# Step 1's attention product in high and low halves, and a folded query weight, in a four-layer graph kernel

**Trace summary.** How to read it: one execution, slowest core, us unless ns; L and a number is a source line. 1 busy time by engine, 2 the same in 40 slices (tenths; PEclk the granted TensorE clock), 3 DMA queues, 4 the chain that set the end, 5 groups by cost and what they waited for, 6 DMA issues and landing times.

```text
span 825.2 us, 8122 instructions
## 1 busy us (share of the span) xinstructions
PE 704.2 (85%) x2750; PEld 461.1 (56%) x2750; DVE 550.3 (67%) x1204; ACT 396.1 (48%) x623; POOL 21.5 (3%) x40
## 2 busy tenths in 40 slices
PE   3999989999977699998899399999992298874897
PEld 2746654578835348883544144444441277663697
DVE  6413439534457874003898998889997789978763
ACT  4481259400345514432889987840007578852000
POOL 1200000020000000000000000000003000000000
PEclk9999989999998799999999789999996599996899
DMA  8400000000000000000000100000002000000001
GB/s 322 164 1 0 18 9 1 0 26 23 29 17 0 0 2 1 1 1 0 1 0 0 46 0 0 1 0 1 1 0 80 1 0 1 1 0 1 0 17 53
DMA packets 13976, 16.94 MB, mean 21 GB/s; under 512 B 3962, under 2 KB 12578, under 8 KB 13932
## 3 DMA queue, kind: packets, MB, share of 16 engines
q1 hardware_dynamic: 13244, 16.00, 5.7%
q10 hardware_dynamic: 688, 0.39, 0.2%
HBM read 13.62 MB, written 2.77 MB: 20 GB/s over the span
## 4 chain that ended last, share of the span: by engine, by line
PE 59%; DVE 25%; ACT 12%; issue 3%; DMA 1%; DVEq 0%; ACTq 0%
PE ps L451 47%; ACT waste L938 4%; PE ps L778 4%; DVE xres L1598 3%; ACT waste L940 3%; PE ps L640 2%; DVE probs L1270 2%; DVE cand L1464 2%; PE ps L785 2%; PE ps L487 2%; DVE xres L1600 2%; DVE probs L1601 2%; DVE bn L1096 1%; DVE cand L1260 1%; DVE xres L1459 1%
## 5 line engine op out<-in xcount | busy, mean ns | idle before, releaser
L451 PE MATMUL ps<-h,gT 128*128 128x256 f32 (+3 forms) x484 | 112.7, 390 | 0.1
L1299 DVE SCALAR_TENSOR_TENSOR xres<-probs,stat 128x1354 f32<-128x1354 f32 x72 | 112.3, 1624 | 0.0
L451 PE MATMUL ps<-adjT,h 128*128 128x512 f32 (+3 forms) x264 | 104.2, 554 | 5.8 <-ACT probs L919 4.0
L451 PE MATMUL ps<-wide,adjT 128*128 128x512 f32 (+3 forms) x242 | 106.4, 595 | 0.0
L451 PEld LDWEIGHTS ps<-h,gT 128*128 128x128 f32 (+3 forms) x484 | 91.8, 193 | 15.0 <-ACT gT L981 0.4
L451 PEld LDWEIGHTS ps<-adjT,h 128*128 128x128 f32 (+1 forms) x264 | 50.4, 193 | 55.9 <-issue 42.0
L451 PEld LDWEIGHTS ps<-wide,adjT 128*128 128x128 f32 (+3 forms) x242 | 45.5, 188 | 59.9 <-issue 59.9
L938 ACT ACTIVATE waste<-probs,stat 128x1354 bf16<-128x1354 f32 (+1 forms) x38 | 54.2, 1425 | 32.5 <-DVE stat L1295 31.5
L640 PE MATMUL ps<-ident,probs 128*128 128x128 f32 (+3 forms) x242 | 32.8, 290 | 29.8 <-DVE stat L1603 28.8
L451 PE MATMUL ps<-wb,hT 128*128 128x256 f32 (+5 forms) x176 | 46.2, 422 | 10.5 <-DVE hT L1118 9.6
L451 PE MATMUL ps<-wb,y 128*128 128x512 f32 (+1 forms) x88 | 41.7, 616 | 15.1 <-ACT wide L1006 13.5
(11 more groups left out here) (243 smaller groups left out, 1084.9 us busy)
## 6 DMA issues: line engine op xcount, KB each, us to landing
probs<-in_adj SPq DMA_DIRECT2D x10, 677.0 KB, 15.3
wb<-in_L_gnn_U SPq DMA_DIRECT2D x6, 256.0 KB, 2.8
x_rows<-xres SPq DMA_DIRECT2D x10, 128.0 KB
wide<-x_rows SPq DMA_DIRECT2D x1, 1280.0 KB
out_rows<-xres SPq DMA_DIRECT2D x10, 128.0 KB
xres<-in_x SPq DMA_DIRECT2D x2, 512.0 KB, 5.5
probs<-in_adj SPq DMA_DIRECT2D x1, 391.4 KB
wb<-in_L_gnn_weight ACTq DMA_DIRECT2D x1, 256.0 KB, 4.4
```

The source lines that it names most:

```text
L451: last = pe.matmul(dst, lhsT, rhs, start=(k == 0), stop=(k == len(pairs) - 1))
L1299: V.scalar_tensor_tensor(dumps[t % 2], probs[:, t, :], limit[:, t:t + 1], probs[:, t, :], ALU.is_ge, ALU.mult, accum_out=S["mass"][:, t:t ...
```

**Old kernel.**

| what | value |
|---|---|
| time, median of 3 runs | 828.37 us (826.17 to 828.52) |
| the profiled execution | 827.02 us |
| its span | 825.2 us |
| mean granted TensorE clock | 0.937 |
| busy: TensorE matmuls | 704.2 us (85%) |
| busy: VectorE | 550.3 us (67%) |
| busy: ScalarE | 396.1 us (48%) |
| busy: GpSimd | 21.5 us (3%) |

**Computes.**

```python
def _adj_from_feats(Xa, W1, W2, W3):
    Q = Xa @ W1
    K = Xa @ W3
    logits = Q @ W2 @ K.T / TAU
    ...                                  # keep the top 0.9 of each row's mass
    return jax.nn.softmax(masked, axis=1)
...
for s in range(STEPS):
    A = _adj_from_feats(Xa, W1, W2, W3)
    Xf = Rf @ Xf
    Xb = Rb @ Xb
    Xa = A @ Xa
    Z = Z + (Xf @ U1[s] + Xb @ U2[s] + Xa @ U3[s])
```

**Modification.** The feature tile is split by GpSimd into a high half in the short format (fp32r) and the rest, also in the short format. For the first step, ScalarE copies the transposed weights into a short-format tile, VectorE subtracts that from PSUM into a low tile, and TensorE sums high x high, high x low and low x high. The ring of PSUM banks is freed by VectorE's subtraction in this step. The weight W1 W2 (twice side by side) is formed once, during layer 2's attention product, and the queries of both steps are projected by it; the product by W2 and the copy of the unfolded queries go. The PSUM banks of queries and keys change, and TensorE's wait for the last mixing of layer 2 moves behind the first two projections.

```diff
-        Q_BANKS, K_BANKS = (0, 1, 6), (2, 3, 7)
+        Q_BANKS, K_BANKS = (4, 6, 2), (5, 7, 3)
...
+            pool.wait_ge(xa_made, NT)
+            for t in range(NT):
+                r = rows(t)
+                pool.wait_ge(h_ready, 2 * NT + t + 1)
+                ch.link(nc.gpsimd.tensor_copy(h_high[0:r, t, :], h[0:r, t, :]))
+                ch.tell(nc.gpsimd.tensor_tensor(h_low[0:r, t, :], h[0:r, t, :], h_high[0:r, t, :], ALU.subtract),
+                        h_split)
...
+                if it == 1:
+                    pe.wait_ge(l2_in, 16 * 5)
+                    pe.wait_ge(xb_taken, NT)
+                    for c in range(C):
+                        last = pe.transpose(bank(6, A, P, c * P), w13[:, c, 0:A], ident[:])
+                    last.then_inc(w1_turned, 1)
+                if it == 3:
+                    pe.wait_ge(w1T_ready, 1)
+                    for c in range(C):
+                        last = product(bank(7, P, 2 * A, 2 * A * c), [(w1T[:, c, :], w2s[:])])
+                    last.then_inc(w12_made, 1)
...
-                for w, b in ((w13[:, :, 0:A], Q_BANKS[g]), (w13[:, :, A:3 * A], K_BANKS[g])):
+                for w, b in ((w12, Q_BANKS[g]), (w13[:, :, A:3 * A], K_BANKS[g])):
...
             def logits(step):
-                for k, (s, n) in enumerate(SLICES):
-                    pe.wait_ge(qk_taken, 9 * step + 2 * k + 1)
-                    product(bank(Q_BANKS[k], 2 * A, n), [(w2s[:], qT[:, s:s + n])]).then_inc(qk_made, 1)
-                pe.wait_ge(qk_taken, 9 * step + 9)
+                pe.wait_ge(qk_taken, 6 * step + 6)
...
-                        pe.wait_ge(pT_ready, job - 4)
+                        pe.wait_ge(pT_ready if step else pT_low_ready, job - 4)
...
-                    product(bank(out_bank(m), r, D), [(pT[0:rows(jt), m % 2, jt, 0:r], h[0:rows(jt), jt, :])
-                                                      for jt in range(NT)]).then_inc(ax_made, 1)
+                    if step:
+                        pairs = [(pT[0:rows(jt), m % 2, jt, 0:r], h[0:rows(jt), jt, :]) for jt in range(NT)]
+                    else:
+                        pe.wait_ge(pT_low_ready, 3 * m + 3)
+                        pe.wait_ge(h_split, NT)
+                        pairs = []
+                        for jt in range(NT):
+                            high, low = (w[0:rows(jt), m % 2, jt, 0:r] for w in (pT_high, pT_low))
+                            vh, vl = (v[0:rows(jt), jt, :] for v in (h_high, h_low))
+                            pairs += [(high, vh), (high, vl), (low, vh)]
+                    product(bank(out_bank(m), r, D), pairs).then_inc(ax_made, 1)
...
-            pe.wait_ge(mix_ready, NT)
-            pe.wait_ge(l2_in, 16 * 5)
+            pe.wait_ge(w12_ready, 1)
             turn_rows(2, 1)
             pe.wait_ge(hT_ready, 14)
             project(0)
             pe.wait_ge(hT_ready, 16)
             project(1)
+            pe.wait_ge(mix_ready, NT)
             turn_rows(2, 2)
...
             def project_out(step):
                 for k, (s, n) in enumerate(SLICES):
-                    dve.wait_ge(qk_made, 9 * step + 2 * k + 1)
-                    ch.tell(V.tensor_copy(qT[:, s:s + n], ps[0:A, Q_BANKS[k], 0:n]), qk_taken)
-
-                    dve.wait_ge(high_ready, 6 * step + k + 1)
+                    low = qw_parts[A:P, s:s + n]
+                    dve.wait_ge(high_ready, 6 * step + 2 * k + 1)
+                    ch.tell(V.tensor_tensor(low, ps[A:P, Q_BANKS[k], 0:n], low, ALU.subtract), qk_taken)
+                    dve.wait_ge(high_ready, 6 * step + 2 * k + 2)
                     ch.tell(V.tensor_tensor(k_low[:, s:s + n], ps[:, K_BANKS[k], 0:n], k_high[:, s:s + n],
                                             ALU.subtract), qk_taken)
...
-            for t in range(NT):
-                keep_few(t)
+            def weights_low(t):
+
+                r = rows(t)
+                for g, group in enumerate(GROUPS):
+                    job = 3 * t + g
+                    dve.wait_ge(pT_ready, job + 1)
+                    b = job % 5
+                    full = [jt for jt in group if rows(jt) == P]
+                    k = len(full)
+                    some = slice(group[0], group[0] + k)
+                    src = ps[:, b, 0:k * P].rearrange("p (q n) -> p q n", n=P)[:, :, 0:r]
+                    ins = V.tensor_tensor(pT_low[:, t % 2, some, 0:r], src, pT_high[:, t % 2, some, 0:r], ALU.subtract)
...
+                    ch.tell(ins, pT_low_ready)
+
+            for t in range(NT + 2):
+                if t < NT:
+                    keep_few(t)
+                if t >= 2:
+                    weights_low(t - 2)
```

More of the change, by code:

```diff
@@ L98, in gnn_stack @@
         w2s = sb("w2s", [A, 2 * A])
+        w12 = sb("w12", [P, C, 2 * A])
         ident = sb("ident", [P, P])
@@ L126, in gnn_stack @@
         dumps = (masked, scratch[:, N:2 * N], gT[:, 0:N])
-        qT = scratch[0:A, 0:N]
+        w1T = gT[0:A, N:N + C * P].rearrange("p (c n) -> p c n", c=C)
         other = (waste, scratch[:, N:N + N // 2].bitcast(BF16))
@@ L153, in gnn_stack @@
         pT = gT[:].rearrange("p (s t n) -> p s t n", s=2, t=NT)
+        pT_high = gT_parts[:].rearrange("p (s t n) -> p s t n", s=2, t=NT)
+        pT_low = scratch_parts[:].rearrange("p (s t n) -> p s t n", s=2, t=NT)
+        h_high = wide_parts[:, 0:NT * D].rearrange("p (t n) -> p t n", t=NT)
+        h_low = wide_parts[:, NT * D:2 * NT * D].rearrange("p (t n) -> p t n", t=NT)
         wsaT = yflat[:, 0:C * D].rearrange("p (c n) -> p c n", c=C)
@@ L226, in gnn_stack @@
         x2_ready = sem("x2_ready")
+        w1_turned = sem("w1_turned")
+        w1T_ready = sem("w1T_ready")
+        w12_made = sem("w12_made")
+        w12_ready = sem("w12_ready")
         qk_made = sem("qk_made")
@@ L245, in gnn_stack @@
         pT_ready = sem("pT_ready")
+        pT_low_ready = sem("pT_low_ready")
+        h_split = sem("h_split")
         ax_made = sem("ax_made")
@@ L310, in turn_bank @@
         def turn_bank(k, g, c):
-            return 4 + 2 * ((g + (k == 1)) % 2) + c
+            return c if k == 2 and g == 2 else 4 + 2 * ((g + (k == 1)) % 2) + c
         def turned_so_far(groups):
@@ L598, in _ @@
                 product(bank(it % 4, rows(it), D + 1), adj_pairs(it, hh1, lhs=probs, n=D + 1)).then_inc(xa_made, 1)
+                if it == 1:
[9 more added lines that the diff above has]
+                    last.then_inc(w12_made, 1)
                 if it == 7:
-                    pe.wait_ge(xb_taken, NT)
                     turn_rows(2, 0)
@@ L906, in softmax_rows @@
                 for k, (s, n) in enumerate(SLICES):
-                    act.wait_ge(qk_made, 9 * step + 2 * k + 2)
+                    act.wait_ge(qk_made, 6 * step + 2 * k + 1)
+                    ch.tell(nc.scalar.copy(qw_parts[:, s:s + n], ps[:, Q_BANKS[k], 0:n]), high_ready)
+                    act.wait_ge(qk_made, 6 * step + 2 * k + 2)
                     ch.tell(nc.scalar.copy(k_high[:, s:s + n], ps[:, K_BANKS[k], 0:n]), high_ready)
-                for k, (s, n) in enumerate(SLICES):
-                    act.wait_ge(qk_made, 9 * step + 6 + k + 1)
-                    ch.tell(nc.scalar.copy(qw_parts[:, s:s + n], ps[:, Q_BANKS[k], 0:n]), high_ready)
                 for t in range(NT):
@@ L974, in turned_weights @@
                     src = ps[:, b, 0:k * P].rearrange("p (q n) -> p q n", n=P)[:, :, 0:r]
-                    ins = nc.scalar.copy(pT[:, m % 2, group[0]:group[0] + k, 0:r], src)
+                    dst = pT if step else pT_high
+                    ins = nc.scalar.copy(dst[:, m % 2, group[0]:group[0] + k, 0:r], src)
                     if k == len(group):
@@ L980, in turned_weights @@
                         jt = group[-1]
-                        ch.tell(nc.scalar.copy(pT[0:rows(jt), m % 2, jt, 0:r],
+                        ch.tell(nc.scalar.copy(dst[0:rows(jt), m % 2, jt, 0:r],
                                                ps[0:rows(jt), b, k * P:k * P + r]), pT_ready)
@@ L1226, in _ @@
             for t in range(NT + 1):
+                if t == 3:
+                    dve.wait_ge(w1_turned, 1)
+                    ch.tell(V.tensor_copy(w1T, ps[0:A, 6, 0:C * P].rearrange("p (c n) -> p c n", c=C)), w1T_ready)
+                if t == 5:
+                    dve.wait_ge(w12_made, 1)
+                    ch.tell(V.tensor_copy(w12[:], ps[:, 7, 0:C * 2 * A].rearrange("p (c n) -> p c n", c=C)), w12_ready)
                 if t < NT:
@@ L1624, in _ @@
             settle_few()
-            for t in range(NT):
-                keep_few(t)
+            def weights_low(t):
[9 more added lines that the diff above has]
+                    ins = V.tensor_tensor(pT_low[:, t % 2, some, 0:r], src, pT_high[:, t % 2, some, 0:r], ALU.subtract)
+                    if k < len(group):
+                        ch.link(ins)
+                        jt = group[-1]
+                        q = rows(jt)
```

(4 more changed lines are left out.)

**Estimate beforehand.** TensorE was taken to bound the first step's transposes and masked products, with VectorE's new work hidden. The terms -9.2 + 0.7 - 5.4 + 1.1 + 0.5 summed to -12.3 us, giving 816.0 us, range 811.5 to 821.0.

**Effect.** Run time went down by 1.6%.

The changed kernel takes 813.81 us (median of 4 runs, 813.09 to 814.92), the one before, run beside it, 827.59 us (826.17 to 828.52). The ratio is 0.9836, with a 95% interval of 0.9815 to 0.9857: 13.8 us, or 1.6%, faster. The profiled execution after has a span of 811.7 us at a mean granted clock of 0.943.

A forecast was written before the change was run, and what follows sets the result against it.

The forecast's parts named there:

- The 33 products: First step's masked product: 33 short-format products take 3.91 us a tile against 4.75, saving 9.2 us over eleven tiles.
- VectorE's masking and low halves: First step's masked product: VectorE's 4.1 us a tile hides under TensorE's new period of 5.3 us.
- The rival: Masked product: transpose, cast, subtraction and product don't overlap; period 9.2 us, costing 33 us, near 856 us; slower: chance 0.04.
- The first product: Start of the first step's masked product: it also awaits the low halves, 0.7 us more.
- Making the folded weight: In a TensorE-bound stage: two transposes and two 128-column pairs of products cost about 1.1 us.
- GpSimd's split: Splitting the features is off the path, but may disturb VectorE by 0.5 us.
- The folded queries: Each logits stage loses three products and the casts behind them: 2.7 us per step, 5.4 in all.
- the end has the same shape: First step's (step 0's) logits stage: its end resembles the other step's, so the fold wins 2.7 us there too.

**Why the prediction was right, and where two of its terms were off.**

The kernel was forecast at 816.0 us (811.5 to 821.0), 12.3 us faster, and measured 813.81, 13.8 us faster. The main cause of that outcome is the rate of TensorE in the first step's masked product: 33 short-format products of 256 columns take 3.9 us a tile, the eleven plain ones took 4.75, and the stretch of eleven tiles fell from 66.74 to 57.30 us. With the halves alone, the queries left unfolded, the stretch was 57.29 us and the kernel took 817.67 us against 826.97.

- The 33 products were forecast at 3.91 us a tile, from products of the same format and width in layer 3, which saves 9.2 us. Measured 3.9 us and 9.44 us. The Trainium skill, in "FP8 and Floating Point Precision", section "TensorE Precision Notes", says that a full 32-bit product takes four passes through the array, one for each pairing of halves. This trace comes near it without meeting it: three pairings made by hand in place of four took 0.82 of the time, where the pass count alone would give 0.75.
- VectorE's masking and low halves were forecast to hide at 4.1 us under a period of 5.3. Measured: period 5.33 us; with 22 of the 33 products left out, the period fell to 4.10 us, all VectorE. The rival, that transpose, cast, subtraction and product of a tile would run one after another at 9.2 us a tile, did not come about.
- The first product was forecast to start 0.7 us later, as it also awaits the low halves. From the end of the early neighbour sums (TensorE's products with the adjacency matrix, just ahead of the masked ones) to the first product it took 4.74 us in place of 3.71, 1.0 us more; with the halves alone also 4.74, with the folded queries alone 3.72. By luck this was covered in this pair of traces by the neighbour sums, which ran 1.06 us shorter (20.87 against 21.93 us), at a mean clock of 0.92 where it was 0.87.
- Making the folded weight was forecast at 1.1 us; measured 1.06.
- GpSimd's split was forecast to disturb VectorE by 0.5 us. From the transposes inside the attention product to the second projection it took 23.79 us with the split and 23.43 without it: 0.36 us.
- The folded queries were forecast to win 2.7 us in each step. In the second step they won 3.63: removing the short detour of products and copies, plus a term that was not in the sum. Query weights of 64 columns used to alternate with key weights of 128, and the folded ones have 128. In the kernel before, widening the query weight alone took the stretch from 14.16 to 13.33 us, 0.83 of the missing 0.93 us.
- The step that was clearly wrong is that in the first step "the end has the same shape" and wins 2.7 us. It won 1.09 us without GpSimd's split, and 0.75 with it. The moved wait let TensorE run the first projection early and then sit idle for 4.25 us; the granted clock behind that was 0.51, the lower of its two levels (1.2 in place of 2.4 GHz), and the second projection, which lies on the path, took 5.38 us in place of 3.84. With the wait put back alone it took 3.70 us at clock 1.00, and the stretch to the logits fell by 1.67 us more, so that the change wins 2.42 us there, GpSimd's 0.36 already paid. Of the 1.67 us, 1.15 were lost again before the first masked product, as the neighbour sums in between took 21.89 us at clock 0.87, in the changed kernel 20.87 at 0.92. The Trainium skill, in "TensorE: Matmul & The Clock Gate", section "What's actually happening", describes a gate that lets through half of the clock's pulses after idling; this trace agrees, with 0.51.

Measured on the two traces, the span fell by 13.5 us, 1.2 us more than the sum of 12.3. The first step's logits brought 1.45 us less than forecast (0.75 in place of 2.2, GpSimd's 0.5 included). Against that stand 0.93 us more in the second step's logits, 0.24 more in the masked products, 0.76 in the stretch ahead of them, where the better clock covered the late start, and 1.31 us ahead of the changed region, in layer 2. There, nothing was changed, but the clock came back sooner behind an idle time of 3.2 us (0.65 before, 1.00 after, from 108 to 112 us). Between the second step's logits and the end, 0.63 us were lost. Neither of the last two was traced to a cause. The gain in layer 2 also showed with the halves alone and with the fold alone (60.38 and 60.56 us from the first neighbour sums to the layer's next projections, 61.82 before), and hardly at all with only the query weight widened (61.64); whether that is chance or follows from the new program was not tried. The stretch from the second step's logits to the end, with the same instructions, took from 434.23 to 436.64 us in the kernels of the experiments, so 0.63 us there says little.

That the total came this close is in part luck. The 1.45 us missing from the first step's logits were made good by gains that the forecast did not have: 0.93 us in the second step's logits, most of it from the weight width, and 1.31 and 0.76 us where TensorE's clock stood higher.

**What to carry to other kernels.**

Price a change of number format from rows of the same format and column count elsewhere in the same kernel, then check that the engine that makes the operands fits under the new period. Here that gave 9.2 us for a measured 9.44. Starting work earlier than it is needed can cost time if it only moves the idle time to just ahead of the product that lies on the path: leave the gap where nothing critical runs behind it. Here the moved wait cost 1.67 us up to the first step's logits, but only 0.52 up to the first masked product, as the clock behind shifted too, so read such a price over more than one stage. And when a stage's output feeds a data-dependent search, its precision has a price in time as well as in error.

**What the runs showed of the hardware that was not expected.**

- Changing the width of the loaded weights costs TensorE time. Six projections alternating between 64 and 128 weight columns took, with three products behind them, 12.11 us; with 128 columns throughout, 11.28 us. A product of four records takes 1.86 to 1.92 us up to its successor where the width changes, and 1.72 us (four spacings of 0.43) where it doesn't. At a change the next load starts 0.95 us after the last in place of 0.43.
- An idle time of 4.25 us on TensorE was followed by 2.9 us at clock 0.51, though the idle stretch itself still reads 1.00; with 0.18 us of idling ahead of the same product it ran at 1.00. Shorter idle times go either way: 2.35 us ahead of the transposes left the first projection of the kernel before at 3.85 us, like its second (3.84); 2.55 us in the kernel with the wait put back were followed by 4.11 us, at a clock of 0.50 from 235 to 237 us, where the changed kernel's first projection takes 3.60. With the halves alone, 2.50 us ahead of the transposes were followed by the same 0.50, and the two projections behind took 8.62 us.
- GpSimd's split of eleven feature tiles (0.42 us for a cast, 0.72 for a subtraction) ran beside VectorE and delayed the path by only 0.36 us. Two VectorE instructions on the path make up that delay: an addition took 0.62 us in place of 0.42, a scaling 0.50 in place of 0.35.
